# A graph kernel's tail rebuilt: rows in pairs, finishing one group later, twelve squares held back

### What does this kernel compute?

```python
# first layer: adj times sigmoid scores, times h, scaled to unit Lorentz norm
x1 = layernorm(x + support / denorm)
# second layer
deg = clip(sum(adj, 1) + 1, 1)
h_neigh = (adj @ x1 + x1) / deg
z = concat([x1, h_neigh], 1) @ W + b
out = relu(z)
out = out / max(norm(out), 1e-12)
x2 = layernorm(x1 + out)
```

### Which lines change?

Rows are handled in nine groups: seven pairs and two single rows. VectorE divides by the degree and adds the row's own part in one instruction for each of four tiles of a row, so GpSimd's addition goes; the second half of VectorE's work (sum with `x1`, squares, variance) and the last multiplication run on whole groups, and so does GpSimd's. VectorE's pass is now: add the rows of group g, scale those of g-1, spread of g-3, finish g-4; GpSimd's is: root of g-2, unit scale of g. Buffers of all rows are kept apart, in space that the sweep has left. Re-read squares of the tail go to three PSUM banks and linear products to four. Twelve squares of column 14 are held back behind the sweep; eight were there before.

```diff
+HELD = 12
+
+GROUPS = [(i, i + 1) for i in range(0, NB - 2, 2)] + [(NB - 2,), (NB - 1,)]
...
+            (beside[s] if s < STEPS and (c < NB - 2 or i < count - HELD) else rest).append((i, c))
     return beside, rest + [(i, NB - 1) for i in range(NB)]
 
...
-        relu_sum = sb("relu_sums", [P, 2, 2, T])
-        degree = sb("degree", [P, 2, T])
-        unit = sb("unit_scale", [P, 4, T])
-        rstd = sb("row_spread", [P, 2, 2, T])
...
-        zz, relu, yc = tail_rows(0, 2), tail_rows(2, 2), tail_rows(4, 4)
-        relu_sq, ysq = h[:, 8 * T:9 * T, :], h[:, 9 * T:10 * T, :]
+        relu_sum = sb("relu_sums", [P, 2, NT])
+        degree = sb("degree", [P, NT])
+
+        unit = x_in[:, 0, 0:2 * NT].rearrange("p (k t) -> p k t", k=2)
+        rstd = x_in[:, 0, 2 * NT:4 * NT].rearrange("p (k t) -> p k t", k=2)
+
+
+        z_rows = h
+        y_rows = kst[:, :].bitcast(F32).rearrange("p (t d) -> p t d", d=D)
+        relu_sq = sup_t[:, :].rearrange("p (t d) -> p t d", d=D)
+        y_sq = q2[:, :, :].rearrange("p b i -> p (b i)").bitcast(F32).rearrange("p (t d) -> p t d", d=D)
...
+        def tiles(g):
+
+            return slice(GROUPS[g][0] * T, (GROUPS[g][-1] + 1) * T)
+
+        def out_tiles(g):
+
+            r = GROUPS[g][0]
+            of = prod[2 * r // NB][:, :, :].rearrange("p t i -> p (t i)").rearrange("p (t d) -> p t d", d=D)
+            return of[:, r % (NB // 2) * T:(r % (NB // 2) + len(GROUPS[g])) * T, :]
...
+        def over(a, g):
+
+            return a[:, tiles(g)].unsqueeze(2).to_broadcast([P, len(GROUPS[g]) * T, D])
...
+        def x1_group(g):
+            return ones_x1[:, tiles(g), 1:D + 1]
...
-        again_bank = [acc_again, sc[0]]
-        z_bank = [sc[1], sc[2]]
+        again_bank = [acc_again, sc[0], sc[3]]
+        z_bank = [sc[1], sc[2], acc_sup, acc_nb]
 
         def again_acc(n):
-            return acc_again if n < FIRST_TAIL else again_bank[(n - FIRST_TAIL) % 2]
+            return acc_again if n < FIRST_TAIL else again_bank[(n - FIRST_TAIL) % 3]
...
         def added_before(n):
 
-            return n if n <= FIRST_TAIL else n - 1
+            return n if n <= FIRST_TAIL else max(FIRST_TAIL, n - 2)
 
         def z_of(i):
-            return z_bank[i % 2][:, 0:T * (D + 1)].rearrange("p (t d) -> p t d", d=D + 1)
+            return z_bank[i % 4][:, 0:T * (D + 1)].rearrange("p (t d) -> p t d", d=D + 1)
...
-            for i in range(NB):
-                sp.wait_ge(m["out_ready"], i + 1)
-                sp.dma_start(out[i], y_out(i)).then_inc(m["out_stored"], 16)
+            for g, rows in enumerate(GROUPS):
+                sp.wait_ge(m["out_ready"], g + 1)
+                for i in rows:
+                    sp.dma_start(out[i], y_out(i)).then_inc(m["out_stored"], 16)
...
                 pe.wait_ge(m["again_added"], LAST_ADD[i] + 1)
                 if i == NB - 1:
                     pe.wait_ge(m["self_added"], NB)
-                if i >= 2:
-                    pe.wait_ge(m["zz_ready"], i - 1)
+                if i == 3:
+                    pe.wait_ge(m["nb_saved"], NB - 1)
+                if i >= 4:
+                    pe.wait_ge(m["zz_ready"], i - 3)
                 for t in range(T):
                     mm = pe.matmul(z_of(i)[:, t, :], nb_t[:, i, t * P:(t + 1) * P], w_lin[:, 2 * D:3 * D + 1],
                                    start=True, stop=True)
...
             turn_x1(NB - 1)
             again(last)
             self_linear(NB - 1)
-            for i in range(1, NB):
+            again(last + 1)
+            for i in range(2, NB):
                 again(last + i)
-                linear(i - 1)
+                linear(i - 2)
+            linear(NB - 2)
             linear(NB - 1)
 
         @block.scalar
...
                 act.activation(self_lin(i), misc[:, 0:T * D].rearrange("p (t d) -> p t d", d=D), ACT.Copy)\
                     .then_inc(m["u_saved"], 1)
 
-            def rectify(i):
-                b = i % 2
-                act.wait_ge(m["zu_ready"], i + 1)
-                if i >= 2:
-                    act.wait_ge(m["y_ready"], i - 1)
-                for t in range(T):
-                    act.activation(relu[:, b, t, :], zz[:, b, t, :], ACT.Relu,
-                                   accum_out=relu_sum[:, b, 0, t:t + 1]).then_inc(m["r_part"], 1)
-                for t in range(T):
-                    act.wait_ge(m["r_part"], i * T + t + 1)
-                    mm = act.activation(relu_sq[:, t, :], relu[:, b, t, :], ACT.Square,
-                                        accum_out=relu_sum[:, b, 1, t:t + 1])
+            def rectify(g):
+                for i in GROUPS[g]:
+                    act.wait_ge(m["zz_ready"], i + 1)
+                    for t in range(i * T, (i + 1) * T):
+                        act.activation(z_rows[:, t, :], z_rows[:, t, :], ACT.Relu,
+                                       accum_out=relu_sum[:, 0, t:t + 1]).then_inc(m["r_part"], 1)
+                if g >= 1:
+                    act.wait_ge(m["r_ready"], g)
+                for i in GROUPS[g]:
+                    for t in range(i * T, (i + 1) * T):
+                        act.wait_ge(m["r_part"], t + 1)
+                        mm = act.activation(relu_sq[:, t % (2 * T), :], z_rows[:, t, :], ACT.Square,
+                                            accum_out=relu_sum[:, 1, t:t + 1])
                 mm.then_inc(m["r_ready"], 1)
 
-            def centre(i):
-                b = i % 2
-                act.wait_ge(m["rn_ready"], i + 1)
-                if i >= 4:
-                    act.wait_ge(m["out_ready"], i - 3)
-                for t in range(T):
-                    mm = act.activation(yc[:, i % 4, t, :], relu[:, b, t, :], ACT.Identity,
-                                        bias=unit[:, 2 * b + 1, t:t + 1], scale=unit[:, 2 * b, t:t + 1])
+            def centre(g):
+                act.wait_ge(m["rn_ready"], g + 1)
+                for i in GROUPS[g]:
+                    for t in range(i * T, (i + 1) * T):
+                        mm = act.activation(y_rows[:, t, :], z_rows[:, t, :], ACT.Identity,
+                                            bias=unit[:, 1, t:t + 1], scale=unit[:, 0, t:t + 1])
                 mm.then_inc(m["y_ready"], 1)
 
             for s in range(STEPS):
...
             save_linear(NB - 1)
-            for i in range(NB + 1):
-                if i < NB:
-                    rectify(i)
-                if i >= 1:
-                    centre(i - 1)
+            for g in range(len(GROUPS) + 1):
+                if g < len(GROUPS):
+                    rectify(g)
+                if g >= 1:
+                    centre(g - 1)
 
         @block.vector
         def _(dve):
...
                 dve.tensor_copy(q2[D:P, i % 2, :], q1[0:D, o]).then_inc(m["q2_ready"], 1)
 
             def scale_linear(i):
-                b = i % 2
                 dve.wait_ge(m["z_ready"], i + 1)
-                if i >= 2:
-                    dve.wait_ge(m["r_ready"], i - 1)
-                then(dve.tensor_scalar(degree[:, b, :], z_of(i)[:, :, D], 1.0, None, ALU.max))
-                then(dve.reciprocal(degree[:, b, :], degree[:, b, :]))
-                dve.tensor_tensor(zz[:, b, :, :], z_of(i)[:, :, 0:D], spread(degree[:, b, :]), ALU.mult)\
-                    .then_inc(m["zz_ready"], 1)
-
-            def spread_of(i):
-                b = i % 2
-                dve.wait_ge(m["y_ready"], i + 1)
-                then(dve.tensor_tensor(yc[:, i % 4, :, :], yc[:, i % 4, :, :], x1_of(i), ALU.add))
-                then(dve.tensor_tensor(ysq[:, :, :], yc[:, i % 4, :, :], yc[:, i % 4, :, :], ALU.mult))
-                then(dve.tensor_reduce(rstd[:, b, 0, :], ysq[:, :, :], AX.X, ALU.add))
-                dve.tensor_scalar(rstd[:, b, 0, :], rstd[:, b, 0, :], 1.0 / D, EPS, ALU.mult, ALU.add)\
+                if i == NB - 1:
+                    dve.wait_ge(m["u_saved"], NB)
+                own = slice(i * T, (i + 1) * T)
+                then(dve.tensor_scalar(degree[:, own], z_of(i)[:, :, D], 1.0, None, ALU.max))
+                then(dve.reciprocal(degree[:, own], degree[:, own]))
+                for t in range(T):
+                    ins = dve.scalar_tensor_tensor(out=z_rows[:, i * T + t, :], in0=z_of(i)[:, t, 0:D],
+                                                   scalar=degree[:, i * T + t:i * T + t + 1],
+                                                   in1=self_lin(i)[:, t, :], op0=ALU.mult, op1=ALU.add)
+                ins.then_inc(m["zz_ready"], 1)
+
+            def spread_of(g):
+                dve.wait_ge(m["y_ready"], g + 1)
+                y, sq = y_rows[:, tiles(g), :], y_sq[:, 0:len(GROUPS[g]) * T, :]
+                then(dve.tensor_tensor(y, y, x1_group(g), ALU.add))
+                then(dve.tensor_tensor(sq, y, y, ALU.mult))
+                then(dve.tensor_reduce(rstd[:, 0, tiles(g)], sq, AX.X, ALU.add))
+                dve.tensor_scalar(rstd[:, 0, tiles(g)], rstd[:, 0, tiles(g)], 1.0 / D, EPS, ALU.mult, ALU.add)\
```

(87 more changed lines are left out.)

### What did one profiled run look like?

How to read it: one execution, slowest core, us unless ns; L and a number is a source line. 1 busy time by engine, 2 the same in 40 slices (tenths; PEclk the granted TensorE clock), 3 DMA queues, 4 the chain that set the end, 5 groups by cost and what they waited for, 6 DMA issues and landing times.

```text
span 1551.0 us, 23668 instructions
## 1 busy us (share of the span) xinstructions
PE 1474.4 (95%) x9056; PEld 641.6 (41%) x9056; DVE 881.6 (57%) x1520; ACT 849.9 (55%) x1530; POOL 304.2 (20%) x673
## 2 busy tenths in 40 slices
PE   6969999999999999999999999999999999999773
PEld 5944444444443434343434333343433333333331
DVE  3757777666575646564655545455454544453355
ACT  3667777767675656554645444454444444442354
POOL 3520303203030303030302002030020300301456
PEclk9869999999999999999999999999999999999865
DMA  9018788778696968786868677777777777778800
GB/s 317 22 42 306 266 302 316 277 277 334 232 372 244 337 230 341 264 338 256 343 248 341 260 295 309 272 298 297 313 284 299 287 285 301 299 296 330 326 21 31
DMA packets 61769, 419.14 MB, mean 270 GB/s; under 512 B 7062, under 2 KB 11351, under 8 KB 11416
## 3 DMA queue, kind: packets, MB, share of 16 engines
q1 hardware_dynamic: 61656, 417.64, 70.6%
HBM read 415.52 MB, written 2.10 MB: 269 GB/s over the span
## 4 chain that ended last, share of the span: by engine, by line
issue 75%; POOLq 16%; POOL 2%; PE 1%; DVE 0%
POOLq L794 15%; POOL row_spread L859 1%; POOLq L838 1%; PE bank L550 0%; POOL row_scalars L850 0%; POOLq L854 0%; POOL row_scalars L820 0%; POOL h L845 0%; POOLq L79 0%; PE bank L573 0%; PE bank L567 0%; PE bank L584 0%; POOL w_folded L864 0%; DVE h L746 0%; DVE product L761 0%
## 5 line engine op out<-in xcount | busy, mean ns | idle before, releaser
L674 ACT ACTIVATE bank<-bank,score_constants 128x512 f32<-128x512 f32 x1024 | 705.8, 749 | 555.8 <-PE bank L515 555.6
L711 DVE TENSOR_TENSOR product<-bank,adjacency_ring 128x512 f32<-128x512 f32 x1024 | 664.8, 689 | 281.6 <-ACT bank L674 280.6
L525 PE MATMUL bank<-product,h 128*64 128x512 f32 x2048 | 482.0, 592 | 0.0
L512 PE MATMUL bank<-q_stack,k_stack 128*64 128x512 f16 x2048 | 393.2, 381 | 2.8 <-PEq L178 2.6
L515 PE MATMUL bank<-q_row_swapped,k_stack 128*64 128x512 f16 x2048 | 392.4, 380 | 0.0
L550 PE MATMUL bank<-adjacency_ring,one_and_x 128*64 128x512 f32 x1088 | 269.7, 621 | 0.0
L721 DVE TENSOR_TENSOR neighbour_t<-bank,neighbour_t 128x512 f32<-128x512 f32 x136 | 94.0, 691 | 301.7 <-PE bank L550 301.7
L537 PE MATMUL bank<-adjacency_ring,one_and_x 128*64 128x512 f32 x960 | 225.9, 592 | 0.0
L525 PEld LDWEIGHTS bank<-product,h 128*64 128x64 f32 x2048 | 143.7, 137 | 193.8 <-issue 148.5
L816 POOL TENSOR_TENSOR work_a<-support_nat 128x256 f32<-128x256 f32 x16 | 9.8, 612 | 1059.7 <-ACT support_nat L633 1059.7
L512 PEld LDWEIGHTS bank<-q_stack,k_stack 128*64 128x64 f16 x2048 | 116.3, 110 | 146.4 <-issue 63.8
(11 more groups left out here) (119 smaller groups left out, 681.6 us busy)
## 6 DMA issues: line engine op xcount, KB each, us to landing
adjacency_ring<-adj_sq SPq DMA_DIRECT2D x392, 1024.0 KB, 6.8
x_of_row<-x_nat SPq DMA_DIRECT2D x16, 128.0 KB, 4.3
x<-product SPq DMA_DIRECT2D x16, 128.0 KB, 1.7
neighbour_t<-x_t SPq DMA_DIRECT2D x1, 1820.0 KB
neighbour_t<-x_t SPq DMA_DIRECT2D x1, 260.0 KB
w_rows_sb<-w_rows SPq DMA_DIRECT2D x1, 193.0 KB, 13.2
wqk_sb<-wqk_t SPq DMA_DIRECT2D x1, 32.5 KB
w_sb<-w_t SPq DMA_DIRECT2D x1, 16.2 KB
```

The costliest lines, as they stand in the source:

```text
L512: pe.matmul(sc[t][o:o + D, :], kst[:, c + o:c + o + D], q1[:, i * S:(i + 1) * S], start=True, stop=False)
L525: mm = pe.matmul(acc_sup[o:o + D, :], h[:, j * T + t, :], prod[s % 2][:, t, :], start=k == 0 and t < 2, stop=k == NB - 1 and t >= 2)
L674: act.activation(sc[t][:, :], sc[t][:, :], ACT.Sigmoid, bias=cst[:, 6:7], scale=cst[:, 5:6]).then_inc(att_ready[t], 1)
L711: dve.tensor_tensor(prod[s % 2][:, t, :], sc[t][:, :], ring[:, slot(n), t, :], ALU.mult)\
```

### What were the times without the change?

| | before |
|---|---|
| time, median of 3 runs | 1552.65 us (1552.53 to 1552.83) |
| the profiled execution's own time | 1552.81 us |
| its span in the profile | 1551.0 us |
| TensorE (PE) busy | 1474.4 us, 95% |
| VectorE (DVE) busy | 881.6 us, 57% |
| ScalarE (ACT) busy | 849.9 us, 55% |
| GpSimd (POOL) busy | 304.2 us, 20% |
| mean granted clock of TensorE | 0.965 |

### What did the forecast say?

The prediction took a loop of waits between VectorE and GpSimd to bound the tail, and VectorE once it was cut. Its sum was 1552.7 - 5.8 - 39.8 + 9 = 1516 us, range 1507 to 1528.

### Faster or slower?

The edit saved 2.5% of the run time.

The changed kernel takes 1514.16 us (median of 4 runs, 1513.99 to 1514.48) against 1552.59 us for the kernel before in the same rounds: a ratio of 0.9753, 95% interval 0.9736 to 0.9770.

A forecast was written before the change was run, and what follows sets the result against it.

The forecast's parts named there:

- shorter rows: In the tail after the sweep, sixteen rows at 3.7 us instead of 6.19 save 16 x 2.5 = 40 us.
- earlier start: Four more held-back squares fill TensorE's 5.82 us wait for GpSimd's last row, so the tail starts about 5.8 us earlier.
- filling and draining: Filling and draining four groups of two rows instead of single rows gives back an estimated 9 us.
- a loop of waits: In the tail, GpSimd's share and VectorE's next addition and scaling alternate at 6.19 us a row; finishing one group later cuts this.
- The row: In the tail, a row was put at 3.7 us: VectorE fullest at about 3.5, ScalarE beside it, TensorE's clock allowed for.
- The held squares: Four more squares held back, 1.75 us each, fill TensorE's 5.82 us wait; the tail starts about 5.8 us earlier.
- TensorE's low clock: In the tail TensorE's clock stood at 0.63 and 0.71, where a row costs it 4.3 us instead of 2.9.
- the banks: The added PSUM banks let TensorE run ahead in the tail; no separate saving was given.
- The rival: A pair's chain through ScalarE, GpSimd and VectorE stays one loop, above 13 us a pair: about 1558 us; chance of slower 0.03.

### Why was the prediction right?

The forecast was 1516 us (1507 to 1528) as a sum of three terms: 40 us from shorter rows, 5.8 us from an earlier start, 9 us lost to filling and draining. Measured: 1514.16 us. The mechanism, a loop of waits that the new order cuts, held. The row was credited to the wrong limit, and two of the terms were off by 5 to 7 us in opposite directions, so that the total came within 2 us is partly luck.

**The main cause is the order of the waits, not the size of the work.** Before, VectorE's finishing multiplication, the last instruction of a row, waited for a power on GpSimd (L859), and GpSimd's program put that power behind the self part (L845) of a later row, which VectorE had scaled (L746) only a moment earlier in the same pass:

```profile
1494.17 0.42 DVE L746 TENSOR_TENSOR h<-bank,degree 128x256 f32<-128x256 f32 x1
1494.67 0.83 POOL L845 TENSOR_TENSOR h<-h,q_stack 128x256 f32<-128x256 f32 x1 [1.88 <-DVE h L746]
...
1497.95 1.03 POOL L859 TENSOR_TENSOR row_spread<-row_spread,minus_half 128x4 f32<-128x4 f32 x1 [0.16 <-issue]
```

VectorE's finishing, addition and scaling took from 1492.83 to 1494.67 us, GpSimd's whole share from there to the next finishing at 1499.02, one after the other: 6.19 us, although VectorE, ScalarE and GpSimd were each busy for only some 3.4 to 3.6 us of it. (GpSimd's busy time leaves out the gaps between its instructions; from end to end its share is 4.3 us.) With VectorE's finish moved one pass later, and nothing else but the buffers that this needs, the row fell to 4.26 us and the kernel to a ratio of 0.9857, 22 of the 38 us. The reverse shows it too: with GpSimd's power moved one pass later in the changed kernel, and nothing else, a pair went from 6.47 to 11.90 us and the kernel back up by 24 us, to 1537.75 us.

**The self part on VectorE** (the addition of a row's own contribution, which GpSimd did before) is worth what it takes off the next limit. With only the finish moved GpSimd set the row; moving its addition into VectorE's division as well brought the row from 4.26 to 3.55 us and the ratio from 0.9857 to 0.9784, 11 us, to 1517.57 us. How much it would bring with the loop uncut was not tried.

**The held squares** (twelve instead of eight kept for behind the sweep) were sized at 5.8 us, the length of TensorE's wait for the last row of `x1`. The tail did start 6.0 us earlier, but the changed kernel with eight squares took 1521.76 us, 7.6 us more (8.5 by the ratios): after the wait TensorE's granted clock was at 0.50 (1.2 of 2.4 GHz) in the rows, and the next square took 3.63 us instead of 1.89. The forecast left that out.

**The row** was put at 3.7 us, with VectorE's 3.5 us as its limit and an allowance for TensorE's low clock. Both reasons were wrong for pairs. The row is 3.24 us, and ScalarE sets it, busy 10.00 of 10 us: 1.91 us of ReLU, 1.91 of squaring and 2.65 of centring for a pair. VectorE, at 9.42 of 10, is close behind; with single rows, tried alone, it did set the row, at 3.55 us. The low clock came with the loop and went with it: with its waits gone TensorE was granted 1.00 until its squares ran out, and with only the finish moved, on the banks of before, it had 0.95 on average from 1468 to 1504 us, against 0.67 in the same stretch before. A row costs it 2.90 us at full clock, less than it costs ScalarE. So by the forecast's own sum 16 rows save 16 x (6.19 - 3.24) = 47 us, not 40.

**Filling and draining** gives back more than the 9 us allowed, an estimate for which the forecast gave no working. The span fell by 38.8 us, of which 6.0 are the start; of the 47 us some 14 are therefore lost. The trace shows most of it at the beginning: from the start of the tail to the first finishing multiplication 32.8 us pass with pairs (1437.65 to 1470.48), 24.4 us before (1443.68 to 1468.07). In the first passes VectorE's additions wait for TensorE's squares, and a pair comes every 5.8 us. The rest is that the sum counted sixteen steps: before, only twelve took about 6.19 us (1468.07 to 1542.05), and in the changed kernel only four pair steps took 6.47 us (1470.48 to 1496.36). The two errors, 7 us too little saved and 5 us too little lost, nearly cancel.

**Pairs and banks bring nothing that can be measured.** With single rows the changed kernel took 1511.71 us, no longer than with pairs: a row costs 3.55 instead of 3.24 us, but the pipeline fills sooner. With two banks for the squares and two for the linear products it took 1513.60 us. The forecast listed the banks as letting TensorE run ahead; it can, but past the filling a row costs TensorE 2.90 us and ScalarE 3.24, so running ahead buys nothing. The Trainium skill, Perfetto Trace Analysis, section Matmul Optimizations, asks to make use of all eight PSUM banks. The runs here show no gain from the added ones. The same page of the Trainium skill, section Optimizing Scalar/DVE Operations, says that grouping into larger operations can improve throughput if the engine is saturated. The traces agree with the condition: VectorE, full with single rows, multiplies a pair in 0.68 us against 0.42 for a row, and the row got 0.31 us shorter with pairs, until ScalarE was the full engine, whose instructions stayed 128 x 64.

**The parts do not simply add.** The order (22 us), the self part (11) and the squares (about 8) make 41 of the 38.4 us. The kernel before with the order and the self part alone was at 1517.57 us, 3.4 us above the changed kernel (4.8 by the ratios), so the squares, pairs and banks together bring less than the squares were worth alone. That the pairs cost a few microseconds fits this; the intervals do not show it.

**The rival**, a pair's chain that stays one loop at above 13 us, did not happen in the changed kernel; with GpSimd's power moved one pass later, which closes the loop again, a pair costs 11.90 us and the kernel 1537.75.

### What carries over to other kernels?

When no engine is full in a stage and the step is longer than the busiest engine's share, follow one wait around until it comes back to its own engine: the step may be that loop, and moving the consumer one pass later can be worth more than any saving of work. Take an engine's share from its first instruction to its last, for the busy time leaves out the gaps (GpSimd here: 3.6 us busy, 4.3 from end to end). Once the loop is cut, the fullest engine sets the step; size each further part of the change by what it takes off that engine, then look again for the next one. Count the filling of the pipeline separately, for here larger groups shortened the step (3.55 to 3.24 us a row) and lengthened the filling (first finishing multiplication at 1456.15 and 1470.48 us).

### What was not expected of the hardware?

- TensorE had its full clock back although it still waited in every row. With just the finish moved, it waited 1.29 to 1.30 us in most rows of 4.26 us from 1480 to 1500 us and was granted 1.00 there; before, with waits of 0.6 to 3.2 us in rows of 6.19 us from 1480 to 1500 us, it was granted 0.63 to 0.71. With the finish moved one square, at 1471.05 us, still ran at the lower clock (3.54 us).
- Pairing rows saves little of GpSimd's power: 128 x 4 took 1.03 to 1.32 us and 128 x 8 took 1.66 or 2.03.
- The same small GpSimd instructions have two durations in one trace: the 128 x 8 scaling (L875) took 0.25 us before 1462 us, when VectorE still waited for squares, and 0.61 to 0.64 us in the five pairs after that, when VectorE was 9 of 10 us busy. In the run with GpSimd's power moved one pass later, where VectorE mostly stands still while GpSimd runs these instructions, the scaling took 0.24 to 0.25 us and the second power (L881) of a pair about 1.66 us every time, against 2.03 us in six of seven here. That fits a clash between the two engines; a run that changes only that was not made.
